# The first graph of an eight-core graph transformer: row maxima ahead of V's weights, column scores taken in place, masks on two engines

### What is the reference?

```python
# layer 0
q, k = heads(x @ Wq + bq), heads(x @ Wk + bk)
attn = softmax(q @ k.T / sqrt(32))                       # 8 heads of 32
out = sum((attn * (adj == r)) @ heads(x @ Wv[r] + bv[r]) for r in range(4))
x = LN(x + out @ Wo + bo)
x = LN(x + gelu(x @ W1 + b1) @ W2 + b2)                  # W1 256x1024, W2 1024x256
# layer 1
e = heads(x @ LQ) @ heads(x @ LK).T
e = where(e >= 0, e, 0.2 * e)
h = softmax(where(adj > 0, e, -9e15)) @ heads(x @ LV)
x = LN(concat(LN(h), x) @ Wffn.T) + x
```

### What does the change do?

For the first graph only: VectorE takes the four row maxima right after the projection of Q and K, copies them into four groups of columns (`mx_g`), and one transposition gives the shift for all 128 rows; V's weights are split after that. `first_cols(g)` takes the column scores of all eight heads from `qk`, so the twelve DMAs into `stack_a` and the one of the shift are left out. Both products of V follow the column scores. VectorE masks heads 4 to 7 as soon as their exponentials are there. The adjacency and `x` of the first graph are loaded earlier. Three more staging slots are used, and the weights W2A, W2B, LQ, LK, LV and WF are loaded and split later, within the first graph's feed-forward network. The next graph's first product of V and the split of its input move behind the first graph's output projection.

```diff
-        B_FIRST_AR = (3, 1, 0, 2)
+        B_FIRST_AR, B_FIRST_V = (3, 1, 0, 2), (5, 0)
...
-        BY_DVE, BY_POOL = (WQ, WK, W1B, W2B, WF), (WO, W1A, W2A, LQ, LK, LV)
-        SLOT = 0, 1, 2, 3, 0, 1, 2, 3, 0, 3, 0
+        BY_DVE, BY_POOL = (WQ, WK, W1A, W1B, WF), (WO, W2A, W2B, LQ, LK, LV)
+        SLOT = 0, 1, 2, 3, 0, 1, 2, 4, 5, 6, 0
...
                     sp.wait_ge(ashift.sem, ashift.at(g2))
-                    sp.dma_start(stack_a[STK:TALL, 0, :, :].bitcast(F32), shift_a[0:H, :].bitcast(F32)).then_inc(ashifted.sem, 16)
-                    if opened(g2):
+                    if not opened(g2):
+                        sp.dma_start(stack_a[STK:TALL, 0, :, :].bitcast(F32), shift_a[0:H, :].bitcast(F32)).then_inc(ashifted.sem, 16)
+                    if opened(g2):
+                        sp.wait_ge(v_mm.sem, v_mm.at(g2))
                         load(xt, xT, g3, "(t p) n -> p t n", ld_xt)
-                        weights(W2B, LQ, LK)
+                        weights(LQ, LK)
                         sp.dma_start(b2_row, w["b2"].partition_broadcast(P)).then_inc(late_loaded, 16)
                         sp.dma_start(norm[:].rearrange("p r c -> p (r c)"), w["norm"].partition_broadcast(P)).then_inc(late_loaded, 16)
-                        weights(LV, WF)
+                        sp.wait_ge(pv1_mm.sem, pv1_mm.at(g2))
+                        weights(W2A, W2B, LV, WF)
...
-                    sp.wait_ge(qk_split.sem, qk_split.at(g3))
-                    for h in (0, 1, 2, 3) if opened(g3) else (2, 0, 1, 3):
-                        stack(h, stack_a, stacked_a)
+                    if not opened(g3):
+                        sp.wait_ge(qk_split.sem, qk_split.at(g3))
+                        for h in (2, 0, 1, 3):
+                            stack(h, stack_a, stacked_a)
...
@@ -421,9 +427,12 @@
             sp.dma_start(v_w[:, 0], v_src[0]).then_inc(v_loaded, 16)
             sp.dma_start(v_w[:, 1], v_src[1]).then_inc(v_loaded, 16)
             sp.dma_start(bv_w, w["bv"][0:2].rearrange("r c -> (r c)").partition_broadcast(P)).then_inc(v_loaded, 16)
-            weights(WO, W1A)
+            weights(WO)
+            sp.dma_start(adj_a[:], adjT[0].rearrange("(t p) n -> p t n", p=P)).then_inc(ld_adj_a.sem, 16)
+            weights(W1A)
             sp.dma_start(bo_b[:], w["bo"].partition_broadcast(P)).then_inc(bo_loaded, 16)
-            weights(W1B, W2A)
+            sp.dma_start(xn[:], x[0].rearrange("(t p) c -> p t c", p=P)).then_inc(ld_xn.sem, 16)
+            weights(W1B)
...
@@ -517,7 +527,7 @@
                     pool.wait_ge(probs_a.sem, probs_a.at(g2, 2))
                     masked(1, nc.gpsimd).then_inc(probs1_done[0].sem, 1)
                     if opened(g2):
-                        weights(LQ, LK, LV)
+                        bias_values(g2)
...
                     pool.wait_ge(att_hi_done.sem, att_hi_done.at(g2))
                     low(att_lo[:], att[:], att_hi[:]).then_inc(att_split.sem, 1)
+                    if opened(g2):
+                        pool.wait_ge(xt_hi_done.sem, xt_hi_done.at(g3))
+                        low(xt_lo[:], xt[:], xt_hi[:]).then_inc(xt_split.sem, 1)
                 if g2 is not None:
                     pool.wait_ge(ln_mv[LN_A].sem, ln_mv[LN_A].at(g2))
                     make_rstd(LN_A, g2)
+                    if opened(g2):
+                        weights(W2A, W2B)
...
                     low(act_lo[:, 0], act[:, 0], act_hi[:, 0]).then_inc(act_split.sem, 1)
+                    if opened(g2):
+                        weights(LQ, LK, LV)
...
-            weights(WO, W1A, W2A)
-            bias_values(0)
+            weights(WO)
...
@@ -596,8 +612,7 @@
                 weights(WQ, WK)
                 act_e.wait_ge(cols_loaded, 16)
                 project(0)
-                weights(WO, W1A, W1B, W2A)
-                values(0)
+                weights(WO, W1A)
                 nc.scalar.activation(b2_n[:], b2_c, ACT.Copy, scale=-1.0).then_inc(b2_neg, 1)
...

@@ -704,7 +719,8 @@
                     act_e.wait_ge(sta_mm.sem, sta_mm.at(g2))
                     exp_cols(3, B_AC[3]).then_inc(probs_a.sem, 1)
                     if opened(g2):
-                        weights(W2B, LQ, LK, LV, WF)
+                        values(g2)
+                        weights(W1B)
...
                 if g2 is not None:
+                    if opened(g2):
+                        weights(W2A, W2B)
+                        act_e.wait_ge(b2_neg, 1)
                     act_e.wait_ge(x1t_mm.sem, x1t_mm.at(g2))
-                    if opened(g2):
-                        act_e.wait_ge(b2_neg, 1)
                     shifted(x1t_hi, B_X1T).then_inc(x1t_hi_done.sem, 1)
...
                     if opened(g2):
-                        act_e.wait_ge(*split_of(LV))
+                        act_e.wait_ge(*split_of(W1A))
                     act_e.wait_ge(up_mm.sem, up_mm.at(g2, 1))
...
                     act_e.wait_ge(up_mm.sem, up_mm.at(g2, 2))
                     gelu(1, B_UP[1]).then_inc(act_done.sem, 1)
+                    if opened(g2):
+                        weights(LQ, LK, LV)
                     act_e.wait_ge(up_mm.sem, up_mm.at(g2, 3))
                     gelu(2, B_UP[2]).then_inc(act_done.sem, 1)
+                    if opened(g2):
+                        weights(WF)
...
             def opening():

+                dve.wait_ge(pool_ready, 9)
+                for r in range(4):
+                    c0 = 0 if r < 2 else 32
+                    nc.vector.tensor_copy(selr[32 * r:32 * r + 32, 0:H], ident[0:32, c0:c0 + H]).then_inc(sel_ready, 1)
+                    nc.vector.tensor_copy(selr[32 * r:32 * r + 32, H:], ident[0:32, 0:H]).then_inc(sel_ready, 1)
                 dve.wait_ge(ld_xt.sem, ld_xt.at(0))
                 nc.vector.tensor_copy(xt_hi[:], xt[:]).then_inc(xt_hi_done.sem, 1)
                 weights(WQ)
@@ -819,6 +845,9 @@
                 split(xt_lo[:], xt[:], xt_hi[:]).then_inc(xt_split.sem, 1)
                 weights(WK)
                 project(0)
+
+            def late():
+
                 dve.wait_ge(v_loaded, 16 * N_V)
...
                     split(W["wv"][1][:, :, r * D:(r + 1) * D], v_w[:, r], W["wv"][0][:, :, r * D:(r + 1) * D]).then_inc(v_split, 1)
-                dve.wait_ge(pool_ready, 9)
-                for r in range(4):
...
-            def late():
-
                 dve.wait_ge(fold_mm, 1)
                 dve.wait_ge(bo_loaded, 16)
                 nc.vector.tensor_tensor(bo_b[:], bo_b[:], bank(B_FOLD)[:, 0], ALU.add).then_inc(bo_done, 1)
-                weights(W1B)
...
-                if g3 is not None and not opened(g3):
+                if g3 is not None and not opened(g3) and not opened(g2):
                     dve.wait_ge(ld_xt.sem, ld_xt.at(g3))
-                    if opened(g2):
-                        dve.wait_ge(v_mm.sem, v_mm.at(g2))
                     nc.vector.tensor_copy(xt_hi[:], xt[:]).then_inc(xt_hi_done.sem, 1)
...
                 if g2 is not None:
                     if opened(g2):
                         dve.wait_ge(rel1_done.sem, rel1_done.at(g2))
-                        dve.wait_ge(*split_of(W2A))
-                        weights(W2B)
-                        dve.wait_ge(*split_of(W2B))
-                        for p in range(2, 4):
+                        dve.wait_ge(*split_of(WO))
+                        for p in range(2, PAIRS):
                             dve.wait_ge(probs_a.sem, probs_a.at(g2, p + 1))
-                            masked(p, nc.vector).then_inc(probs1_done[1].sem, 1)
+                            masked(p, nc.vector).then_inc(probs1_done[p // 2].sem, 1)
...
                     dve.wait_ge(att_a.sem, att_a.at(g2))
                     nc.vector.tensor_copy(att_hi[:], att[:]).then_inc(att_hi_done.sem, 1)
+                    if opened(g2):
+                        dve.wait_ge(ld_xt.sem, ld_xt.at(g3))
+                        nc.vector.tensor_copy(xt_hi[:], xt[:]).then_inc(xt_hi_done.sem, 1)
+                        weights(W1A, W1B)
...
                     maximum(3, row_banks(g3)[3]).then_inc(mx_a_done.sem, 1)
+                    if opened(g3):
+                        dve.wait_ge(mx_a_done.sem, mx_a_done.at(g3))
+                        nc.vector.tensor_copy(mx_g.rearrange("p t (g c) -> p t g c", g=GH)[:, :, :, 0:H],
+                                              mx_a[:].unsqueeze(2).broadcast_to([P, NT, GH, H])).then_inc(mx_g_done, 1)
...
                     dve.wait_ge(amt_mm.sem, amt_mm.at(g3))
-                    shift(bank(B_AMT)[0:H, 0, :]).then_inc(ashift.sem, 1)
-                    if opened(g3):
-                        for group in range(1, GH):
-                            shift(bank(B_AMT)[0:H, 0, :], group).then_inc(first_shift, 1)
+                    rows = P if opened(g3) else H
+                    shift(rows, bank(B_AMT)[0:rows, 0, :]).then_inc(ashift.sem, 1)
...
-            def first_cols():
-
+            def first_cols(g):
+
```

(107 more changed lines are left out.)

### Where does the old version spend its time?

One profiled execution on the slowest core, in us unless ns is written; L12 is line 12 of the kernel. 1 busy time (PEld: TensorE's weight loads), 2 busy tenths in 40 slices (PEclk: granted clock), 3 DMA queues, 4 the chain that ended last, 5 costly groups with the idle time before them and its releaser, 6 DMA issues.

```text
span 452.0 us, 9707 instructions; the slowest of 8 cores (443.4 to 452.0 us)
## 1 busy us (share of the span) xinstructions
PE 413.2 (91%) x3746; PEld 360.1 (80%) x3746; DVE 366.4 (81%) x899; ACT 264.0 (58%) x555; POOL 218.0 (48%) x238
## 2 busy tenths in 40 slices
PE   6478698999999999999999999999999999999981
PEld 6365598778987898689878987899888978888961
DVE  2864759478879997899889988998899979976682
ACT  2314150639763985489548954795479656864720
POOL 2517424662668255834493549345844564340020
PEclk9869999999999999999999999999999999999597
DMA  7936334062506161507151623253235324000001
GB/s 192 234 98 199 94 90 121 3 165 66 145 3 164 32 156 49 145 20 187 49 130 34 161 76 88 77 130 107 68 99 121 90 49 116 2 25 0 2 24 31
DMA packets 30247, 41.16 MB, mean 91 GB/s; under 512 B 4016, under 2 KB 18160, under 8 KB 30064
## 3 DMA queue, kind: packets, MB, share of 16 engines
q1 hardware_dynamic: 30192, 40.46, 35.1%
HBM read 14.69 MB, written 2.10 MB: 37 GB/s over the span
## 4 chain that ended last, share of the span: by engine, by line
PE 58%; DVE 23%; DMA 5%; ACT 4%; SPq 3%; POOL 3%; issue 2%; POOLq 0%; DVEq 0%; ACTq 0%
PE pair L1246 32%; PE pair L1273 10%; PE pair L1297 4%; SPq L341 3%; DVE leaky_s L933 3%; PE pair L1261 3%; PE pair L1398 3%; PE pair L1353 2%; DVE stats L865 2%; PE pair L1287 2%; DVE qk L949 2%; DVE pair L924 2%; POOL rstd L465 1%; DMA leaky_s<-in_w 1%; DMA stack_r<-qk 1%
## 5 line engine op out<-in xcount | busy, mean ns | idle before, releaser
L617 ACT ACTIVATE leaky_s<-leaky_s,low_r 128x256 f32<-128x256 f32 x124 | 61.5, 498 | 13.3 <-DVE low_r L933 11.8
L469 POOL TENSOR_TENSOR act_r_lo<-act,act_r_hi 128x512 fp32r<-128x512 f32 x32 | 45.2, 1413 | 44.8 <-DVE act_r_hi L1159 32.5
L463 POOL TENSOR_TENSOR rstd<-mv,eps 128x2 f32<-128x2 f32 x32 | 7.4, 231 | 98.9 <-DVE mv L869 98.9
L610 ACT ACTIVATE leaky_s<-pair 128x1024 f32<-128x1024 f32 x28 | 28.8, 1029 | 37.6 <-PE pair L1287 33.8
L327 POOL TENSOR_TENSOR probs<-probs,rel 128x512 f32<-128x512 f32 x32 | 37.6, 1200 | 16.5 <-DVE rel L1070 14.6
L933 DVE CUSTOM_DVE_ANT_0 leaky_s<-pair,off_q 128x256 f32<-128x256 f32 x112 | 40.5, 417 | 0.0
L605 ACT ACTIVATE probs<-pair 128x1024 f32<-128x1024 f32 (+1 forms) x30 | 30.1, 1011 | 17.7 <-PE pair L1297 17.3
L943 DVE TENSOR_REDUCE mx_a<-pair 128x4 f32<-128x1024 f32 x32 | 38.3, 1220 | 0.8 <-PE pair L1353 0.6
L924 DVE TENSOR_TENSOR pair<-pair,leaky_s 128x1024 f32<-128x1024 f32 x28 | 34.4, 1228 | 4.5 <-ACT leaky_s L610 4.3
L1444 PE MATMUL pair<-ones 128*128 128x128 f32 x196 | 28.1, 301 | 9.7 <-DVE mx_a L943 8.6
L1444 PEld LDWEIGHTS pair<-ones 128*128 128x128 f32 x196 | 26.5, 215 | 11.0 <-DVE mx_a L943 8.8
(11 more groups left out here) (226 smaller groups left out, 1216.3 us busy)
## 6 DMA issues: line engine op xcount, KB each, us to landing
stack_a<-qk SPq DMA_DIRECT2D x96, 128.0 KB, 2.4
stack_r<-qk SPq DMA_DIRECT2D x84, 128.0 KB, 2.4
xt<-in_xT SPq DMA_DIRECT2D x8, 256.0 KB, 2.9
xn<-in_x SPq DMA_DIRECT2D x8, 256.0 KB, 3.0
adj_a<-in_adjT SPq DMA_DIRECT2D x8, 256.0 KB, 3.4
adj_q<-in_adj SPq DMA_DIRECT2D x8, 256.0 KB, 3.3
out<-n SPq DMA_DIRECT2D x7, 256.0 KB, 2.1
leaky_s<-in_w SPq DMA_DIRECT2D x3, 512.0 KB, 9.6
```

The source lines that it names most:

```text
L469: return nc.gpsimd.tensor_tensor(dst, src, hi, ALU.subtract)
L617: last = nc.scalar.activation(rows[:, k, t], rows[:, k, t], ACT.Exp, scale=-1.0, bias=low_r[:, p, k, t:t + 1], accum_out=den_r[:, t, k * G ...
```

### What were the times without the change?

| what | value |
|---|---|
| time, median of 3 runs | 449.7 us (449.64 to 450.85) |
| the profiled execution: its time, its span on the slowest core | 453.83 us, 452.0 us |
| spans of the 8 cores | 443.4 to 452.0 us |
| busy share: TensorE, VectorE, ScalarE, GpSimd | 91%, 81%, 58%, 48% |
| TensorE busy in 0 to 14.4, 14.4 to 23.4, 23.4 to 33.3 us | 10.97, 1.73, 7.91 us |
| TensorE busy in 33.3 to 41.2, 41.2 to 54.2 us | 7.02, 7.93 us |
| TensorE busy in 95 to 150, 150 to 200 us | 54.45, 49.21 us |
| granted clock of TensorE, 23.4 to 33.3 us and 95 to 200 us | 0.68 and 1.00 |
| exponential of a pair of PSUM banks (line 657), mean of 32 | 1025 ns |
| maximum of a pair of PSUM banks (line 943), mean of 32 | 1220 ns |

### What was predicted before the run?

Until about 95 us the first graph's chain of waits bounds the kernel, then TensorE, busy nearly all the time. 14 us gained at the output projection less 6 us given back is 8 us, perhaps 9: 441 us, range 436 to 446.

### Faster or slower?

Change in run time: -1.5%.

| | before | after |
|---|---|---|
| time, median of 4 runs each | 449.67 us | 442.59 us (441.98 to 444.7) |
| ratio to before | 1 | 0.9847, 95% interval 0.9808 to 0.9885 |
| the profiled execution: time and span of the slowest core | 453.83, 452.0 us | 442.98, 441.1 us |

What follows compares the result with a forecast made beforehand.

Steps and rivals of the forecast that it cites:

- Maxima ahead, 9 us at the column scores: First graph: maxima start near 16.2 us instead of 23.4, column scores near 23 us instead of 32.1: 9 us gained.
- Masks that no longer wait for W2B: First graph, heads 4 to 7: masks, before from 43.65 us, run in 28 to 33 us beside GpSimd's.
- The products and the reciprocal: End of first graph's attention chain: products with the exponentials 3.6 us, then reciprocal 3.3 us; attention output near 38.5 us.
- What is given back: First graph, mostly its feed-forward network: 6 us of the 14 us gained are lost again.
- the next graph's split and product: Behind the first graph's output projection: the next graph's product of V now stands there, costing 1.4 us.
- ScalarE's two copies of W2: Ahead of x1's high part: ScalarE copies W2A and W2B, 1.06 us each, costing 2.1 us.
- The copies among the gelus: First graph's feed-forward network: LQ, LK, LV and WF between ScalarE's gelus; about 2 us of their 2.9 us show.
- The 0.5 us allowed for GpSimd's low parts ahead of a norm: Before a rstd: GpSimd's low parts were allowed 0.5 us of loss.
- The sum: Whole kernel: 14 us gained up to the output projection less 6 us given back, 8 us faster, perhaps 9.

### Why was the prediction right in its sum, and where a step of it missed?

**The main cause.** The first graph's work ahead of its attention output is a chain that no other graph overlaps, and it became 13 us shorter (high part of the attention output at 48.2 us before and 35.25 us after, median of eight cores); 7.1 us of that reached the time. Two parts of the change must come together for it. With V's weights split ahead of the maxima again, and nothing else altered, the kernel lost 3.1 of its 7.1 us (the interval, 0.9887 to 0.9948 of the time before, lies just above that of the kernel after, 0.9808 to 0.9885); with the column scores of heads 4 to 7 taken again from the stacks, which twelve DMAs fill, it lost 5.2 us. The two sum to more than 7.1 us, so they seem to overlap, which no run with both undone has shown: without stacks the early maxima are of use to all eight heads at once, and with stacks half of the heads wait for DMAs, the last of which landed at 26 us on the core looked at, though its maxima were as early as in the kernel after.

**Maxima ahead, 9 us at the column scores: right in size, too narrow in its reason.** The forecast had the column scores 9 us earlier, 7 us of it since V's weights no longer stand ahead of the maxima; they came 8.6 us earlier (28.45 to 19.85 us), or 8.45 us counted from each core's row scores. But undoing only that order delayed the maxima by 2.4 us and the column scores by 4.25 us. Part of that is not V's weights: the step from the maxima to the column scores took 7.3 us instead of 5.9 us on the median core, as matmuls on the ones matrix ran there at the lower clock. What is missing to the 8.45 us has three sources. With GpSimd's low parts of W1A and W2A back in the opening as well, VectorE stood behind GpSimd and the maxima came another 1.75 us later. By the trace of the kernel before, the eight small copies that make the selector (the columns of 0 and 1 by which TensorE adds the shift to the column scores) stood ahead of the maxima, 1.05 us where none of them waited, and two products of V stood between the maxima and the column scores, 3.96 us on the slowest core; no run undid these two alone. This is the step that failed: the sum put the gain at the maxima down to V's weights alone, which is one of several moves, and gave the stacks no price, though they decide whether the early column scores are worth anything. In the trace before the stacks' DMAs showed no wait, since the twelve were done and the shift's transfer passed behind TensorE's other work; a transfer that hides behind a long chain becomes the chain when that is shortened.

**Masks that no longer wait for W2B: right in sign, and smaller than the step says.** The forecast let the masks run beside GpSimd's from 28 to 33 us and be off the path; they ran from 24.0 to 30.0 us on the slowest core, and the attention output waited for the products instead. With the masks behind a piece of W2 again, the attention output came 2.8 us later and the kernel lost 2.1 us by its median ratio, with intervals that overlap. The forecast's 5 us for the four masks were 5.96 us beside GpSimd's, and 2.50 us where GpSimd was idle.

**The products and the reciprocal: right in length, by luck in part.** The forecast's 3.6 us for the products with the exponentials was 3.66 us. But it put the reciprocal, 3.3 us, on the path behind them. The reciprocal took 3.35 us and ran beside TensorE, from 29.90 us, when VectorE's masks ended, to 33.25 us. What stood on the path instead were TensorE's two last products (2.04 us) and two groups of matmuls on the ones matrix (1.73 us), to 33.95 us. The second of these groups ran after the masks had ended at 30.0 us and so covered no wait. Without the two groups the path could be about 0.7 us shorter, until the reciprocal ends it (an estimate from these times); no run left them out.

**What is given back: right in kind, 6 us forecast; 4.3 us by the medians** (from 12.95 us at the attention output to 8.7 us at the second layer's input) **and 5.3 us between the slowest cores of the two traces.** On the latter the next graph's split and product cost 2.0 us between the output projection and x1, the input of the feed-forward network (forecast 1.4 us: TensorE also waits for GpSimd's split, which took 2.23 us beside VectorE's weight splits), and ScalarE's two copies of W2 cost 2.0 us (forecast 2.1 us). The copies among the gelus cost 1.3 us net (forecast 2 us): part of what they cost came back, since VectorE's count of known edges, beside GpSimd before, took 0.69 instead of 1.78 us. The 0.5 us allowed for GpSimd's low parts ahead of a norm did not show. That the copies could simply be made earlier is not so: moved into ScalarE's idle time they made the kernel 3.6 us slower than it is now, as ScalarE waited for the load and GpSimd's low parts held VectorE for 5 us.

**The sum.** The forecast's 14 us less 6 us met a measured 13 us less 4.3 us on the median core, and a further 1.6 us that got lost up to the end. That the total came within 1.6 us is luck to that extent: the misses partly cancel.

**The clock was not the cause of the gain.** From 15 to 25 us the granted clock was 0.55 to 0.83 before and 1.00 after. With the ones matmuls between the maxima left out, the clock was 0.58 from 18 to 25 us on the core shown and the attention output came 2.35 us later, and the kernel was still as fast as after the change (ratio to before 0.9825 against 0.9847, intervals overlapping).

**From the second layer's input to the end** the gain shrinks from 8.7 to 7.8 us on the median core and to 7.1 us in the time. That is within what two executions of one kernel differ by, and no cause is given for it.

**Left open.** With V's weights first and GpSimd's low parts of W1A and W2A back in the opening, all of the gain was gone (ratio 1.0003), but the attention output was still 7.25 us ahead of before when counted from the row scores. Where the remaining time went was not found. Nor does a delay of the attention output give the loss in time one for one: 2.35 us cost nothing without the ones matmuls, and 2.8 us cost 2.1 us with the masks behind W2.

### What carries over to other kernels?

Where only the start of a kernel is unoverlapped, follow its chain to the end and then ask of every transfer and copy that ran beside it whether it would be done in time for a chain that is 10 us shorter; undo each part of a change alone, as the losses may sum to more than the gain (here 3.1, 5.2 and 2.1 us against 7.1 us). Work that is moved out of the way must be put where both its loads have landed and the engine that shares its operands' memory is idle: idle time of the engine that does it is not enough.

### What did the runs show of the hardware?

VectorE and GpSimd slow each other in operations with two operands in SBUF: VectorE's four masks took 2.50 us alone and 5.96 us beside GpSimd's, GpSimd's four 4.50 and 5.44 us, and a pair of VectorE's operations that takes 0.88 us lasted 5.00 us and ended with GpSimd's two low parts. A copy of 32x8, with one operand, took 2.26 us beside a 2.34 us operation of GpSimd, and 0.16 us without. By the Trainium skill's page "SBUF — State Buffer", section "SBUF: two separate sides", the two engines share a pair of ports which one instruction holds whole while the other engine waits; these rows agree with that, and show VectorE losing more of the two.

A small DMA behind large ones on the same queue was late twice: with the stacks back, the 8 KB of the shift were issued only at 21.46 us, 1.9 us after VectorE had made them, since twelve issues of 128 KB ahead of them took 9.42 us, and landed 4.67 us after, where transfers into the same tensor needed 2.3 to 2.5 us in the kernel after.

With V's weights first, TensorE was without work for 4.7 us, and then took 5.66 us, at a granted clock of 0.62, for ones matmuls that take 3.64 us at 1.00 in the kernel after. There, on core 0, they delayed the turning of the maxima (their transposition) by 1.8 us; with these matmuls left out of the kernel after, the granted clock was 0.58 and the time was no longer.
